# One kernel, its five engine programs and its bank table in another order

### What does this kernel compute?

```python
x = L0_attn_x                                   # 16 x 512 x 256
xn = _layernorm(x)
# branch 1: a mixer with a state, and a gated feed-forward
def mixer(x):
    z, xBC, dt_raw = split(x @ in_proj_w.T)
    u, Bm, Cm = split(silu(causal_conv4(xBC)));  Bm, Cm = Bm / |Bm|, Cm / |Cm|
    dt = softplus(dt_raw + dt_bias)
    # for each step t (damped oscillator of 16 states per head, 8 heads of 64):
    #   S = 1 / (1 + dt^2 A);  w = S (w - dt A y + dt B u);  y = y + dt w;  o = y . C
    return ((o + D * u) * silu(z)) @ out_proj_w.T
h = xn + mixer(_rmsnorm(xn))
hn = _rmsnorm(h)
a = h + (silu(hn @ gate_w.T) * (hn @ up_w.T)) @ down_w.T
# branch 2: 64 features, each through a small relu network
s = xn @ Win + bin_
g = (relu(s[..., None] * W1 + b1) * W2).sum(-1) + b2
out = x + a + g @ Wout + bout
```

### What was edited?

The bank table and the lists of calls of GpSimd, ScalarE, VectorE and TensorE get another order. No function changes its body, no call is added or dropped, and the list of the DMA queue's calls stays. The core of the diff (TensorE's list up to the windows of sequence 0, and parts of the others):

```diff
-LAST_PROJECTED = ("z0", "u1")
+LAST_PROJECTED = ("u3", "u0")
 BANK_JOBS = {
-    "a0": [("xrT0", 0), ("z3", 0), ("xrT0", 1), ("Bs", 0), ("recC", 0), ("u2", 1), ("tU1", 0), ("inc1", 0),
+    "a0": [("xrT0", 0), ("z1", 0), ("xrT0", 1), ("dt", 1), ("tS0", 0), ("u1", 1), ("tU1", 1), ("inc0", 1),
...
-    "k0": [("BC", 0), ("xrT1", 1), ("Cs", 0), ("ratio", 0), ("z0", 1), ("K00", 0), ("tS2", 0), ("recC", 1),
+    "k0": [("BC", 0), ("z0", 0), ("z3", 1), ("K01", 0), ("tU1", 0), ("inc1", 0), ("O2", 0), ("tS1", 1),
...
-    "o": [("u3", 0), ("z3", 1), ("K11", 0), ("K01", 0), ("K21", 0), ("K30", 0), ("out1", 0), ("K20", 1),
+    "o": [("u3", 0), ("ratio", 0), ("z2", 1), ("Bs", 1), ("ssq", 1), ("Cs", 1), ("u0", 1), ("K01", 1),
...
 # GpSimd
-            clear_outputs()
             half_scales(0)
-            clear_sources(3)
             half_scales(1)
             row_ratios()
+            clear_outputs()
+            clear_sources(3)
...
             source_envelopes(0)
+            source_products(0)
             source_features(0)
-            source_products(0)
             state_sources(0)
...
 # ScalarE
             source_exponentials(0)
+            tap(0, "u2")
+            layer_norm(1)
+            tap(0, "u3")
+            state_exponentials(0)
             exponentials(0)
+            step_sizes(1)
+            first_sources_by_head()
+            softplus(1)
             tap(1, "u3")
-            step_sizes(1)
-            read_input(0)
-            softplus(1)
+            features(1)
+            source_by_step(0, 0)
             tap(1, "BC")
-            first_sources_by_head()
-            features(1)
+            tap(1, "u2")
             logarithms(1)
-            state_exponentials(0)
-            tap(1, "u2")
...
 # VectorE
             time_products(0)
-            steps(1)
             time_features(0, 0)
             time_features(0, 1)
             time_features(0, 2)
             time_features(0, 3)
+            steps(1)
             scale_features(0)
             convolution(1, "BC")
             sums(1)
+            convolution(1, "u2", "u3")
+            mask_kernel(0, 1, 0)
             low_bc(1)
-            convolution(1, "u2", "u3")
-            mask_kernel(0, 1, 1)
-            scale_features(1)
...
 # TensorE: the list before, from the transposes of sequence 1
-            normed_rows(1, 1)
-            token_squares(0)
-            project_low(0, "u2")
-            normed_rows(1, 0)
-            project_low(0, "z0")
-            project_high(1, "z1")
-            project_high(1, "BC")
-            spread_rows(0, "Bs")
-            project_high(1, "dt")
...
-            project_low(1, "BC")
-            spread_rows(0, "Cs")
-            spread_ratio(0)
-            project_high(1, "z2")
-            project_high(1, "z3")
-            project_high(1, "u2")
-            project_high(1, "u0")
-            project_low(1, "u2")
-            project_low(1, "z2")
-            project_high(1, "z0")
-            project_low(1, "u0")
-            project_low(1, "z1")
-            project_low(1, "z0")
-            source_by_step(0, 0)
...
 # and after
+            project_high(1, "z3")
+            read_norms(0)
+            project_high(1, "dt")
+            project_high(1, "u3")
+            project_low(1, "z3")
+            project_high(1, "z0")
+            project_low(1, "dt")
+            project_low(1, "u3")
+            project_low(1, "z0")
+            project_high(1, "BC")
+            project_high(1, "u2")
+            project_high(1, "z1")
+            spread_ratio(0)
+            project_low(1, "BC")
+            source_by_step(0, 0)
+            project_low(1, "u2")
+            project_high(1, "u1")
+            project_low(1, "z1")
+            project_low(1, "u1")
+            project_high(1, "z2")
+            project_low(1, "z2")
+            source_by_step(0, 1)
+            window_kernel(0, 1, 0)
+            window_kernel(0, 0, 1)
...
```

More of the change, by code:

```diff
@@ L644, in _ @@
             source_envelopes(1)
+            gate(0, 0)
             source_features(1)
-            gate(0, 0)
+            gate(0, 1)
             source_products(1)
-            gate(0, 1)
             gate(0, 2)
@@ L659, in _ @@
             split_gate_up(1, 0)
+            hidden_scale(0)
             gate(1, 0)
-            hidden_scale(0)
-            down_low_parts(0)
             gated_low_parts(0)
             out_low_parts(0)
+            down_low_parts(0)
+            gate(1, 1)
+            out_low_parts(1)
             down_low_parts(1)
+            out_low_parts(2)
+            gated_low_parts(1)
             down_low_parts(2)
-            out_low_parts(1)
             down_low_parts(3)
-            gate(1, 1)
-            out_low_parts(2)
+            out_low_parts(3)
+            gate(1, 2)
+            gate(1, 3)
+            gated_low_parts(2)
             down_low_parts(4)
+            gated_low_parts(3)
             down_low_parts(5)
[L673 to L678, removed]
             inner_low_parts(0)
-            gated_low_parts(3)
-            output_bias(0, 0)
+            inner_low_parts(2)
             hidden_scale(1)
             residuals(1, 0)
-            inner_low_parts(2)
+            residuals(0, 0)
             output_bias(1, 0)
             inner_low_parts(1)
+            output_bias(0, 0)
             residuals(0, 1)
@@ L691, in _ @@
             residuals(1, 1)
+            output_bias(0, 1)
             output_bias(1, 1)
-            output_bias(0, 1)
         @block.scalar
@@ L988, in _ @@
             softplus(0)
+            tap(0, "u0")
             tap(0, "BC")
@@ L991, in _ @@
             logarithms(0)
+            spreader()
             table("tanh")
@@ L995, in _ @@
             table("silu")
+            silu_bc(0)
+            high_bc(0)
             gate_silu(0, 1)
-            tap(0, "u3")
-            silu_bc(0)
+            gate_silu(0, 3)
             gate_silu(0, 2)
             squares(0)
-            gate_silu(0, 3)
-            tap(0, "u0")
-            high_bc(0)
+            read_input(0)
+            tap(0, "u1")
             token_squares(0)
-            spreader()
             inputs(1, 0)
@@ L1035, in _ @@
             silu_u(0)
             tanh(1)
-            read_input(1)
+            high_bc(1)
+            squares(1)
+            gate_silu(1, 2)
+            tokens(0, 0)
             table("tanh")
             arctan(1)
-            tokens(0, 0)
-            layer_norm(1)
             source_by_step(0, 1)
+            tokens(0, 1)
             table("log")
             source_exponentials(1)
-            tokens(0, 1)
+            token_squares(1)
+            tokens(0, 2)
+            read_input(1)
@@ L1046, in _ @@
             table("trig")
             trig(1)
+            source_by_step(0, 2)
             layer_norm(0)
-            source_by_step(0, 2)
             tap(1, "u0")
-            tokens(0, 3)
-            tokens(0, 2)
-            unit(0)
             table("log")
             exponentials(1)
+            tokens(0, 3)
+            tap(1, "u1")
+            gate_up_high_parts(0)
             state_exponentials(1)
-            gate_up_high_parts(0)
-            unit(1)
             gate_up_high_parts(1)
-            tap(1, "u1")
@@ L1061, in _ @@
             table("silu")
             silu_u(1)
-            unit(2)
+            hidden_squares(0, 0)
+            unit(0)
+            tokens(1, 1)
+            hidden_squares(0, 1)
             source_by_step(1, 0)
             tokens(1, 0)
-            hidden_squares(0, 0)
+            unit(1)
+            unit(2)
+            source_by_step(1, 1)
             unit(3)
-            tokens(1, 1)
-            source_by_step(1, 1)
             unit(4)
-            unit(5)
-            hidden_squares(0, 1)
@@ L1073, in _ @@
             down_high_parts()
[L1074 to L1079, removed]
             normed_hidden(0, 0)
             normed_hidden(0, 1)
+            tokens(1, 3)
+            gated_high_parts(0)
+            unit(5)
+            unit(6)
+            source_by_step(1, 2)
+            unit(7)
+            tokens(1, 2)
+            out_high_parts()
+            gates(0, 0)
             unit(8)
-            tokens(1, 3)
@@ L1084, in _ @@
             unit(9)
+            unit(10)
+            gates(0, 1)
             gated_high_parts(1)
-            unit(10)
+            gates(0, 2)
             unit(11)
-            gated_high_parts(2)
             unit(12)
-            gates(0, 0)
-            gates(0, 1)
-            inner_high_parts(0, 0)
             unit(13)
@@ L1095, in _ @@
             unit(15)
-            gates(0, 3)
[L1097 to L1101, removed]
+            inner_high_parts(0, 0)
+            inner_high_parts(0, 2)
+            gated_high_parts(2)
+            gates(0, 4)
+            gated_high_parts(3)
+            inner_high_parts(0, 1)
+            unit_outputs(0)
+            gates(0, 3)
+            inner_high_parts(0, 3)
             last_gate(0)
```

(253 more changed lines are left out.)

53 lines of the change are left out of this document (7 added, 46 removed), and 28 rows, old and new, of the table BANK_JOBS.

### What does the profiler show before the change?

One profiled execution on the slowest core, in us unless ns is written; L12 is line 12 of the kernel. 1 busy time (PEld: TensorE's weight loads), 2 busy tenths in 40 slices (PEclk: granted clock), 3 DMA queues, 4 the chain that ended last, 5 costly groups with the idle time before them and its releaser, 6 DMA issues. The chain is left out here.

```text
span 168.7 us, 3130 instructions; the slowest of 8 cores (165.1 to 168.7 us)
## 1 busy us (share of the span) xinstructions
PE 149.6 (89%) x1042; PEld 123.5 (73%) x1042; DVE 127.1 (75%) x288; ACT 110.5 (66%) x204; POOL 99.5 (59%) x117
## 2 busy tenths in 40 slices
PE   3779888687669999999787999999999999999993
PEld 1248665365457988886666898878889998888992
DVE  0888999899999989999996699799375342213951
ACT  3179898997796999998653697642879831162400
POOL 8780602988042913691799284979999179970000
PEclk9999999999956999999999999999999999999999
DMA  5883130922574000079780250000000000000007
GB/s 118 204 250 24 3 2 1 279 85 41 85 200 110 4 0 4 4 186 235 169 191 3 79 175 0 0 6 0 0 0 4 0 0 0 0 4 0 0 7 242
DMA packets 25455, 11.45 MB, mean 68 GB/s; under 512 B 17568, under 2 KB 24160, under 8 KB 25440
## 3 DMA queue, kind: packets, MB, share of 16 engines
q1 hardware_dynamic: 23328, 11.00, 27.2%
q10 hardware_dynamic: 2112, 0.26, 1.0%
HBM read 6.53 MB, written 1.05 MB: 45 GB/s over the span
## 5 line engine op out<-in xcount | busy, mean ns | idle before, releaser
L575 POOL TENSOR_TENSOR uz<-yw,uz 128x512 f32<-128x512 f32 x8 | 12.0, 1510 | 9.4 <-DVE yw L1220 9.4
L1563 PE MATMUL ps_a<-xrh,w_hi 128*128 128x512 f32 x30 | 12.3, 408 | 3.4 <-ACT xrh L759 2.4
L1392 DVE SCALAR_TENSOR_TENSOR unit_sum<-hk,w,unit_sum 128x512 f32<-128x512 f32 x15 | 14.4, 960 | 1.1 <-ACT hk L730 0.9
L730 ACT ACTIVATE hk<-sf,b1s,w 128x512 f32<-128x512 f32 x16 | 12.7, 806 | 1.1 <-DVE unit_sum L1392 1.1
L1564 PE MATMUL ps_a<-xrh,w_lo 128*128 128x512 f32 x30 | 11.8, 393 | 0.0
L883 ACT ACT_TABLE_LOAD x9 | 11.5, 1283 | 0.2
L1563 PE MATMUL ps_k<-xrh,w_hi 128*128 128x512 f32 x20 | 8.5, 427 | 2.9 <-DVE sf L1156 2.9
L1563 PEld LDWEIGHTS ps_a<-xrh,w_hi 128*128 128x128 f32 x30 | 5.6, 188 | 6.1 <-ACT xrh L759 3.1
L1571 PE MATMUL ps_a<-xrl,w_hi 128*128 128x512 f32 x30 | 9.9, 419 | 0.2 <-DVE xrl L1248 0.2
L1563 PE MATMUL ps_t<-xrh,w_hi 128*128 128x512 f32 x20 | 8.0, 402 | 1.0 <-DVE uz L1273 1.0
L567 POOL TENSOR_TENSOR w_lo<-rows,w_hi 128x352 fp32r<-128x352 f32 x8 | 8.5, 1096 | 0.0
(11 more groups left out here) (393 smaller groups left out, 535.2 us busy)
## 6 DMA issues: line engine op xcount, KB each, us to landing
rows<-wgu_t SPq DMA_DIRECT2D x2, 704.0 KB, 7.3
rows<-x SPq DMA_DIRECT2D x4, 256.0 KB, 5.6
TFK<-wi_t SPq DMA_DIRECT2D x2, 512.0 KB, 6.2
TFK<-tf_all SPq DMA_DIRECT2D x4, 256.0 KB, 3.5
rows<-x SPq DMA_DIRECT2D x2, 512.0 KB, 5.7
wd<-wd_t SPq DMA_DIRECT2D x1, 768.0 KB, 6.8
SFK<-SF SPq DMA_DIRECT2D x12, 64.0 KB, 2.2
TFK<-tf_all SPq DMA_DIRECT2D x4, 192.0 KB, 3.4
```

Of the source, the lines that this page charges most:

```text
L575: pool_tt(zs[b][:, :, at], yw[:, w % 2], zs[b][:, :, at], ALU.mult).then_inc(ev["yg_done"][b], 1)
L730: act(hk[:, r % 2], sf[:], ACT.Relu, bias=b1s[:, r:r + 1], scale=w1[:, r:r + 1]).then_inc(ev["unit_ready"], 1)
L1392: stt(unit_sum[:], hk[:, r % 2], w2[:, r:r + 1], before, ALU.mult, ALU.add).then_inc(ev["unit_added"], 1)
L1563: mm(ps[:], w_hi[:, k, at], xrh[:, k], start=(k == 0), stop=False)
```

### How fast was the old version?

| | us |
|---|---|
| median of 3 executions | 169.87 (169.21 to 172.82) |
| profiled execution, its own time | 170.48 |
| its span on the slowest core (core 3) | 168.7 |
| spans of the eight cores | 165.1 to 168.7 |
| busy: TensorE, its weight loads | 149.6, 123.5 |
| busy: VectorE, ScalarE, GpSimd | 127.1, 110.5, 99.5 |

### What happened to the run time?

The kernel now needs 1.3% more time.

The changed kernel takes 171.82 us (median of 9, 170.44 to 175.25) against 170.10 us of the kernel before on the same chip: a ratio of 1.0128, 95% interval 1.0083 to 1.0173. It is slower by 1.3%, about 2.2 us. The prediction said 168.2 us.

A forecast was written before the change was run, and what follows sets the result against it. The prediction took TensorE to bound the kernel: 169.9 us, less 2.9 for a wait removed, plus 1.2 for a new wait, gave 168.2 us with the clock left as it was; range 164.8 to 172.4 us.

The forecast's parts named there:

- TensorE sets the time: TensorE bounds the kernel, fully busy in 100:110 and almost so to the end; gains lie ahead of 90 us.
- - 2.9 us: In 40:50, TensorE's 2.90 us wait for the ratio bank goes, covered by 1.8 us added work and 1.1 us earlier freeing.
- + 1.2 us: New TensorE wait: high part of u1, sequence 1, needs the source transposes' bank, which only ScalarE frees; 1.2 us.
- The transfer: In 80:90, the first kernel of sequence 1 still waits 1.8 us for its transfer, again first in line.
- The way to the other side: Before the first window kernels, ScalarE's reordered work, about 3 us, delays features; TensorE runs dry: 173.5 us; over 2% slower: 0.21.
- the back half only repacks the same work: Behind 90 us, TensorE is almost fully busy and can only repack the same matmuls, so nothing is won there.
- The clock: Granted clock of 0.85 in 40:50 and 0.81 in 50:60, worth up to 3.4 us; assumed to stay as it was.

### Why was the prediction wrong?

**The main cause.** The changed order puts the low part of projection u3 of the first sequence behind two spreads, the squares and the transposes on TensorE. The rows of both sequences share one buffer, so ScalarE's copy of the second sequence's rows waits for that low part (1.5 us and more), and VectorE, next in the chain and now ordered to take the later of the two copies first, stands still for 1.7 to 3.0 us at 31 us. VectorE is busy 96 to 98% of the time from 20 to 80 us in the kernel before and cannot make it up. With that one call of TensorE moved to the front, and all else as changed, the kernel takes 0.998 (0.992 to 1.004) of the time before; as changed it takes 1.013 (1.008 to 1.017). VectorE's new order has a part in it (about 1.0 of the 2.4 us by which its low parts start later), but the one moved call suffices to give the loss back. A smaller loss, which the sum had no term for, is 0.5 us: VectorE's features of the second sequence take 4.54 us instead of 3.29 beside GpSimd's products, and only 0.71 us are won elsewhere. The time lies inside the stated range, 164.8 to 172.4 us; it moved the other way, so that is no credit to the reasoning.

**The step that failed first: "TensorE sets the time", ahead of 90 us.** TensorE was busiest over the whole span (149.6 us against 127.1 of VectorE), but not in the stretch that the sum was about: there VectorE worked 57.7 us of 60 in the slowest core, TensorE 52.0. The row of the windows view that the prediction quoted for TensorE's 7.10 us had VectorE's 9.86 us three columns on. The Trainium skill, page "Perfetto Trace Analysis", section "Optimization Strategy", says that the most-contended engine can change from one regime of a kernel to the next; by this rule, the trace agrees: VectorE is the busier up to 80 us, TensorE from 100 us on (10.00 us of 10 in 100:110, VectorE 9.01).

**The term "- 2.9 us" of the sum.** The wait for the ratio bank was a wait for VectorE, and thus slack of TensorE. It did go, and others of 2.2 to 2.7 us and 1.4 to 2.1 us came in its place. One of its two reasons was misread: the prediction had VectorE free the bank 1.1 us earlier, as the step sizes move behind the features, but the scaling that frees it still stands behind both, and it started at 49.1 us instead of 47.1. The wait went since TensorE came to the bank later still, by the added work and the new wait. Taking away that wait alone, in the kernel before, by scaling earlier on VectorE, made it slower by 1.6% (0.8 to 2.5); TensorE waited 2.8 to 4.3 us a little later, and its low clock fell on the kernel products that VectorE needs next. Adding 1.4 us of TensorE work ahead of ScalarE's copy lengthened the mean span by 1.9 us, though TensorE had 2.9 us of waiting right behind.

**The term "+ 1.2 us".** The new wait for the bank of the source transposes came, of 2.2 to 2.7 us. The mechanism was right and the size half of it, but it was worth nothing: with the low part of u3 in front and the loss given back it still stood at 2.8 us in every core.

**The transfer.** The wait for the features of the second sequence was expected to stay at 1.8 us, its length in the slowest core. In the changed kernel it is 1.2 us at most, and the first sequence's transfer is waited for instead, 1.4 to 2.1 us.

**The way to the other side.** The prediction named layer norm and state exponentials in front of ScalarE's exponentials, later features and a low clock that lasts longer, with 173.5 us. The features of the first sequence did start 0.9 us later, but the wait at 31 us, earlier in the same chain, explains it: with the low part moved to the front they start at 43.1 us, 0.8 us before those of the kernel before, with ScalarE's order as changed.

**What held.** The back half only repacks the same work: from the second half of the output projection to the end it takes 83.7 us before and 83.5 us after.

**The clock.** The sum left it as it was. It fell in two episodes instead of one (in the slowest cores), and TensorE's busy time rose from 149.6 to 152.1 us there. It has a share in the loss. It lengthened VectorE's wait at 31 us from 1.7 to about 3.0 us in two cores, and in the slowest core it made the first kernel products slow (2.08 us instead of 1.16), for which VectorE then waited. Two runs that differ in that low part alone (both with GpSimd's source products moved ahead) put the share at about a quarter: late, it costs 2.1 us in the mean span of all cores, and 1.6 us among cores whose mean clock was 0.985 or more. And the lower clock came with the late low part: with that call moved to the front, the mean clock rose from 0.967 to 0.980 in that pair, and from 0.969 to 0.986 without the other edit (0.988 before).

### What carries over to other kernels?

Choose the pacing engine by stretch, not by span: where VectorE is busy 97% of a stretch, a wait of TensorE for it can be slack, and what counts is the time at which VectorE's next input comes. TensorE counts again where VectorE waits for its products, and there its clock does too: the same eight products took 1.16 us or 2.08. In a reordered program look first for the last reader of a shared buffer and for what now stands in front of it; here one low part of 0.7 us, which made the last use of the shared rows start at 29.0 us instead of 26.8 with it moved to the front (same core), decided the result.

When calls of VectorE and GpSimd that collide are swapped, look what they collide with next: here the features won 1.25 us and another operation lost 0.72. Only the difference is won.

### What did the runs show of the hardware?

VectorE and GpSimd lengthen each other. One multiply-add of VectorE (`X<-X,cn`, 128x512, both inputs in SBUF) takes 0.68 us alone and 1.40 us beside GpSimd's product, and that product (128x384) takes 0.90 us where it meets no such operation and 1.35 beside one. The eight feature operations take 3.27 us alone and 4.54 us beside two products. The Trainium skill, page "SBUF — State Buffer", section "SBUF: two separate sides", describes the shared port pair as an exclusive lock between a GpSimd operation that reads SBUF and a VectorE operation with two SBUF inputs. The trace agrees that they hinder each other: in these rows both grow, by 0.72 and 0.45 us, and they end one after the other (before, core 5: VectorE's operation ahead at 73.02, the product at 73.79, `X<-X,cn` at 74.33 us).

The granted clock can stay at a value between its two levels. In one profile, of the changed kernel with the low part of u3 in front, it stood at 0.81 on all eight cores from 88 us to the end, with TensorE busy all the time up to 160 us; the same kernel ran at 1.00 there in another, on another chip. With it the mean span was 177.5 us instead of 166.6. The Trainium skill, page "TensorE: Matmul & The Clock Gate", section "Seeing it yourself", names such a value, 13/16, as that of a peak-current limiter.
